# Layer 3's first product on eight cores: halves of x3 stacked in 128 rows, against 64-row halves in pairs

### Which function is being tuned?

```python
x = x + L0(x)     # per-entry 32x32 channel mix
x = x + L1(x)     # rank-16 adapter pair over the 512 steps
x = x + L2(x)     # gated MLP 512 -> 1376 -> 512 with rank-16 adapters
x = x + L3(x)     # per-entry channel MLP 32 -> 64 -> 32:

xm = x * cmask[:, :, None]
h = einsum('bct,bch->bht', xm, W_sess[session_ids]) + b_sess[session_ids][:, :, None]
h = gelu(h)
out = einsum('bht,hs->bst', h, W2) + b2[None, :, None]
return out * tmask[:, None, :]
```

### What was edited?

64-row matmuls in pairs.

Layer 3's weights are held once for each group (`w3h`, `w3l`: one 128x128 tile for each of 4 groups, where there were 8), so 4 gathers, 4 roundings and 4 low parts take the place of 8 each in layer 2's time. x3 is split into two plain tiles, `x3h` and `x3l`, with one operation on 128 partitions each in place of two on 64. `layer3_a` makes three passes of 64-row matmuls for each half; the two halves take turns, from partitions 0 to 63 and 64 to 127, and write to two different banks of PSUM. The last part's two halves therefore move to other banks than before, with two waits ahead of them. The high passes wait only for the rounding.

```diff
-        w3h, w3l = place("w3h", [P, 2 * G, P], R32), place("w3l", [P, 2 * G, P], R32)
+        w3h, w3l = place("w3h", [P, G, P], R32), place("w3l", [P, G, P], R32)
-        x3s = place("x3s", [P, 2, 2, T], R32)
+        x3h, x3l = place("x3h", [P, 2, T], R32), place("x3l", [P, 2, T], R32)
 def hidden(n, h):
-    if n < G - 1:
-        return [[turn[0], turn[1]], [turn[2], rank]][n % 2][h][:]
     w = PARTS[n][2]
-    return (rank if n == LATE else turn[2])[:, h * w:(h + 1) * w]
+    if n == LATE:
+        return (xp[:, G - 2, 0:w] if h else turn[1][:, 0:w])
+    return [[turn[0], turn[1]], [turn[2], rank]][n % 2][h][:, 0:w]
 # ScalarE, x3_high(n)
-    copy(x3s[0:SIDE, g % 2, 0, t], src[0:SIDE], s_x3h)
-    copy(x3s[SIDE:P, g % 2, 1, t], src[SIDE:P], s_x3h)
+    copy(x3h[:, g % 2, t], src, s_x3h)
 # ScalarE, gelu(n)
-    act.wait_ge(s_hid, 2 * n + (h + 1 if n < G - 1 else 2))
+    act.wait_ge(s_hid, 2 * n + h + 1)
 # VectorE, x3_low(n)
-    dve.wait_ge(s_x3h, 2 * n + 1)
-    low(x3s[SIDE:P, g % 2, 0, t], src[0:SIDE], x3s[0:SIDE, g % 2, 0, t], s_x3l)
-    dve.wait_ge(s_x3h, 2 * n + 2)
-    low(x3s[0:SIDE, g % 2, 1, t], src[SIDE:P], x3s[SIDE:P, g % 2, 1, t], s_x3l)
+    dve.wait_ge(s_x3h, n + 1)
+    low(x3l[:, g % 2, t], src, x3h[:, g % 2, t], s_x3l)
 # TensorE, layer3_a(n)
-    if n >= 2:
+    if 2 <= n < LATE:
         pe.wait_ge(s_f1, before(n) + 1)
-    g = PARTS[n][0]
+    if n == LATE:
+        pe.wait_ge(s_gelu, 2 * 2 + 2)
+        pe.wait_ge(s_x3f, G - 1)
+    g, t = PARTS[n][0], steps_of(n)
+
+    def half_rows(h, stat, mov, first, last):
+        return mm(hidden(n, h), stat[side(h), g, :], mov[side(h), g % 2, t], first, last)
+
+    pe.wait_ge(s_x3h, n + 1)
     for h in range(2):
-        pe.wait_ge(s_x3l, 2 * n + h + 1)
-        mm(hidden(n, h), w3h[:, 2 * g + h, :], x3s[:, g % 2, h, steps_of(n)], True, False)
-        mm(hidden(n, h), w3l[:, 2 * g + h, :], x3s[:, g % 2, h, steps_of(n)], False, True).then_inc(s_hid, 1)
+        half_rows(h, w3h, x3h, True, False)
+    for h in range(2):
+        half_rows(h, w3l, x3h, False, False)
+    pe.wait_ge(s_x3l, n + 1)
+    for h in range(2):
+        half_rows(h, w3h, x3l, False, True).then_inc(s_hid, 1)
```

More of the change, by code:

```diff
@@ L57 @@
 B3_AT = 3
-I_C0, I_C3, I_C2, I_C1, I_LEN, I_SEQ, I_S, I_P3, I_P2, I_PD, I_CD = 0, 4, 12, 14, 30, 38, 42, 43, 44, 45, 46
+I_C0, I_C3, I_C2, I_C1, I_LEN, I_SEQ, I_S, I_P3, I_P2, I_PD, I_CD = 0, 4, 8, 10, 26, 30, 34, 35, 36, 37, 38
 I_KIND = I_CD + AS
@@ L131, in build_program @@
         idt = sb("idt", [P, NI + NK], I32)
-        idx3, idx2, idxd = sb("idx3", [P, 2 * G], I32), sb("idx2", [P, Q], I32), sb("idxd", [P, AS], I32)
+        idx3, idx2, idxd = sb("idx3", [P, G], I32), sb("idx2", [P, Q], I32), sb("idxd", [P, AS], I32)
         chosen1 = sb("chosen1", [P, NB], F32)
-        live = sb("live", [P, 2 * G], F32)
+        live = sb("live", [P, G], F32)
         seqf = sb("seqf", [P, G], F32)
@@ L170, in build_program @@
         place = at(at_l1)
-        w3raw, bdl = place("w3raw", [P, 2 * G, P], F32), place("bdl", [P, G, T], R32)
+        w3raw, bdl = place("w3raw", [P, G, P], F32), place("bdl", [P, G, T], R32)
         at_w0 = nc.sbuf_base
@@ L447, in _ @@
                 if c in (1, 2):
-                    for i in range(G * (c - 1), G * c):
+                    for i in range(Q * (c - 1), Q * c):
                         gather(w3raw[:, i, :], w3t, idx3, i, d_w3)
@@ L586, in _ @@
                 if c == B3_AT + 1:
-                    act.wait_ge(d_w3, 16 * 2 * G)
+                    act.wait_ge(d_w3, 16 * G)
                     act.wait_ge(s_btl, EARLY)
                     act.wait_ge(s_cols, 4)
-                    for i in range(2 * G):
+                    for i in range(G):
                         last = nc.scalar.activation(w3h[:, i, :], w3raw[:, i, :], ACT.Copy, scale=live[:, i:i + 1])
@@ L767, in _ @@
             t1_mask(1)
-            indices(idx3, I_C3, 2 * G, I_P3, CH * 2)
+            indices(idx3, I_C3, G, I_P3, CH * 2)
             indices(idxd, I_CD, AS, I_PD, RK * GB)
             t1_low(1)
-            nc.vector.tensor_scalar(live[:], idt[:, I_LEN:I_LEN + 2 * G], const(K_CH), None, ALU.is_gt).then_inc(s_cols, 1)
+            nc.vector.tensor_scalar(live[:], idt[:, I_LEN:I_LEN + G], const(K_CH), None, ALU.is_gt).then_inc(s_cols, 1)
             nc.vector.tensor_copy(seqf[:], idt[:, I_SEQ:I_SEQ + G]).then_inc(s_cols, 1)
@@ L1211, in integers @@
     by_group = lambda v: np.repeat(v.reshape(G, GB), CH, 1).T
-    by_side = lambda v: np.tile(np.repeat(v.reshape(2 * G, 2), CH, 1), (1, 2)).T
     ids = np.zeros((P, NI + NK), np.int32)
     ids[:, I_C0:I_C0 + G] = by_group(own("itok_B_0_15"))
-    ids[:, I_C3:I_C3 + 2 * G] = by_side(own("itok_B_0_7"))
+    ids[:, I_C3:I_C3 + G] = by_group(own("itok_B_0_7"))
     ids[:, I_C2:I_C2 + Q] = np.repeat(own("itok_B_2_6").reshape(Q, QB), RK, 1).T
     ids[:, I_C1:I_C1 + NB] = own("itok_B_3_7")[None, :]
-    ids[:, I_LEN:I_LEN + 2 * G] = by_side(own("_lenS"))
+    ids[:, I_LEN:I_LEN + G] = by_group(own("_lenS"))
     ids[:, I_SEQ:I_SEQ + G] = by_group(own("itok_B_2182_4065"))
```

### What did one profiled run look like?

The page is one execution under the profiler, slowest core; times in us unless marked ns, Lnnn a source line. Parts: engine busy times, 40 slices in busy tenths (PEclk is TensorE's granted clock), DMA queues, the critical chain, the costliest instruction groups (busy, mean ns, idle before and its releaser), DMA issues.

```text
span 160.8 us, 2621 instructions; the slowest of 8 cores (158.7 to 160.8 us)
## 1 busy us (share of the span) xinstructions
PE 150.6 (94%) x830; PEld 129.3 (80%) x830; DVE 87.3 (54%) x139; ACT 72.8 (45%) x122; POOL 69.6 (43%) x63
## 2 busy tenths in 40 slices
PE   5859899999799999999999999999999999999990
PEld 4749899888588888888888888888887888888950
DVE  1886536844375666608239732152430464959882
ACT  3034684557307446079833430443533104694660
POOL 3707148828897888230455230333323030035352
PEclk9999999999999999999999999999999999999997
DMA  4966847999999855241042041020000000000113
GB/s 125 181 165 152 220 154 214 252 287 355 312 230 297 324 95 171 58 138 62 7 130 65 0 114 49 4 49 2 0 2 0 4 0 0 0 0 4 65 65 130
DMA packets 6716, 18.02 MB, mean 112 GB/s; under 512 B 1216, under 2 KB 1616, under 8 KB 6448
## 3 DMA queue, kind: packets, MB, share of 16 engines
q1 hardware_dynamic: 4864, 11.46, 25.5%
q0 software_dynamic: 1696, 6.37, 13.3%
q10 hardware_dynamic: 144, 0.04, 0.2%
HBM read 16.81 MB, written 1.05 MB: 111 GB/s over the span
## 4 chain that ended last, share of the span: by engine, by line
PE 82%; DMA 6%; issue 3%; POOL 3%; ACT 2%; SPq 0%; DVE 0%; DVEq 0%; ACTq 0%; POOLq 0%
PE turn L904 49%; PE xp L904 23%; PE rank L904 8%; DMA xraw<-x 6%; POOL adraw L393 1%; PE xp L994 1%; POOL btl L409 1%; POOL actr L409 1%; PE turn L913 1%; ACT graw L622 1%; POOL gl L409 0%; ACT bth L481 0%; DVEq L100 0%; ACT agt L481 0%; ACT x3s L481 0%
## 5 line engine op out<-in xcount | busy, mean ns | idle before, releaser
L904 PE MATMUL turn<-xth,wgh 128*128 128x512 f32 (+1 forms) x88 | 34.6, 393 | 0.0
L904 PE MATMUL turn<-xth,wgl 128*128 128x512 f32 (+1 forms) x88 | 34.5, 392 | 0.0
L904 PE MATMUL turn<-xtl,wgh 128*128 128x512 f32 (+1 forms) x88 | 34.3, 390 | 0.0
L904 PE MATMUL xp<-wdh,actr 128*128 128x512 f32 (+3 forms) x98 | 28.2, 371 | 1.1 <-POOL actr L409 1.1
L670 DVE TENSOR_TENSOR actf<-turn,sil 128x512 f32<-128x512 f32 (+1 forms) x11 | 7.6, 692 | 39.4 <-PE turn L904 39.4
L409 POOL TENSOR_TENSOR actr<-actf,actr 128x512 fp32r<-128x512 f32 (+1 forms) x11 | 16.0, 1451 | 26.7 <-ACT actr L481 26.7
L409 POOL TENSOR_TENSOR btl<-btraw,bth 128x512 fp32r<-128x512 f32 (+1 forms) x11 | 14.4, 1312 | 23.1 <-ACT bth L481 23.0
L509 ACT ACTIVATE sil<-turn 128x512 f32<-128x512 f32 (+1 forms) x11 | 6.6, 597 | 31.5 <-PE turn L904 31.5
L904 PEld LDWEIGHTS xp<-wdh,actr 128*128 128x128 f32 (+1 forms) x98 | 17.3, 189 | 4.0 <-issue 1.2
L904 PEld LDWEIGHTS turn<-xtl,wgh 128*128 128x128 f32 (+1 forms) x88 | 16.3, 185 | 3.8
L904 PEld LDWEIGHTS turn<-xth,wgh 128*128 128x128 f32 (+1 forms) x88 | 16.4, 186 | 3.1
(11 more groups left out here) (141 smaller groups left out, 274.8 us busy)
## 6 DMA issues: line engine op xcount, KB each, us to landing
wgraw<-wgu_t SPq DMA_DIRECT2D x10, 512.0 KB
wdraw<-wd_t SPq DMA_DIRECT2D x10, 256.0 KB
xraw<-x SPq DMA_DIRECT2D x2, 512.0 KB, 7.2
out<-fo SPq DMA_DIRECT2D x3, 256.0 KB, 2.1
wgraw<-wgu_t SPq DMA_DIRECT2D x1, 384.0 KB
w0raw<-w0t SPq DMA_DIRECT2D x1, 272.0 KB, 2.9
b1raw<-b1t SPq DMA_DIRECT2D x1, 256.0 KB, 9.2
a1raw<-a1t SPq DMA_DIRECT2D x1, 256.0 KB, 9.3
```

The costliest lines, as they stand in the source:

```text
L904: return nc.tensor.matmul(dst, stat, mov, start=start, stop=stop, skip_group_check=True)
```

### What were the times without the change?

| | before |
|---|---|
| time, median of 3 runs | 162.65 us (161.72 to 163.37) |
| profiled execution | 162.36 us; span of its slowest core 160.8 us |
| spans of the eight cores | 158.7 to 160.8 us |
| TensorE busy | 150.6 us, 94% of the span |
| 24 to 137 us (layer 2) | TensorE 111.94 busy of 113 |
| 137 to 153 us (layer 3 among the last down products) | TensorE 16.00, VectorE 13.21, ScalarE 10.91, GpSimd 4.92 busy of 16 |
| 153 us to the end | TensorE 3.40, VectorE 4.34, ScalarE 2.17, GpSimd 2.61 |
| the chain of waits, share of the span | TensorE 82%, DMA 6%, issue 3%, GpSimd 3%, ScalarE 2% |

### Faster or slower?

Change in run time: +0.5%.

| | before | after |
|---|---|---|
| time, median of 22 runs each | 161.98 us | 162.63 us |
| ratio to before, 95% interval | | 1.005 (1.0031 to 1.0069) |
| profiled execution: spans of the cores | 158.7 to 160.8 us | 159.9 to 160.6 us |
| TensorE busy | 150.6 us | 151.2 us |
| VectorE, ScalarE, GpSimd busy | 87.3, 72.8, 69.6 us | 83.8, 69.3, 66.0 us |

The kernel became slower by 0.5%. All three other engines do less, and yet the kernel ends later. To find where the time went, four marks on each core's timeline divide the span.

The account below looks back on a forecast made before the run. The prediction took TensorE to bound the kernel until about 152 us and summed 162.65 - 0.8 (pairs) + 0.6 (changes of row count) - 0.4 (end) = 162.05, say 162.1 us. Its range was 160.9 to 163.6 us.

Parts of the forecast that it names:

- the pairs: Layer 3's parts 0 to 3: two 64-row matmuls run together, three slots for four, 0.8 us less in all.
- the changes of row count: Around the 64-row matmuls of four parts: going from 128 rows to fewer and back costs 0.15 us each, 0.6 us.
- -0.4 us at the end: Before the fourth part's gelu: one ScalarE rounding of 128 partitions for two of 64 takes about 0.4 us off.
- TensorE's matmuls count in full up to about 152 us: 137 to 153 us: TensorE is busy throughout; lighter ScalarE and VectorE work and four fewer gathers before 152 us gain nothing.
- The strongest rival forecast: Parts 0 to 3: pairs run serially, six slots for four, +1.6 us, 164.4 us; slower by over 1%: 0.16.

### Why was the prediction wrong?

The forecast was 162.1 us from a median of 162.65 us, a gain of 0.5 us; measured was a loss of 0.5%, 161.98 to 162.63 us in the medians of all runs. That 162.63 us lies near the forecast and inside the range of 160.9 to 163.6 us is luck: the forecast was counted from a median of three runs that was 0.7 us higher than that of all, and its direction was wrong. In what follows, a slot is the distance between the starts of two 128-row matmuls that follow each other, 0.23 us with 512 columns and 0.12 us with 256. The dense stretch is the time from the first product of layer 2's down adapter to its last, in which TensorE has layer 3's first products of parts 0 to 3 (groups 0, 1, 2 and the first half of group 3) among the last down products. The end is what follows, to the last matmul, with the last part. The dense stretch went from 16.48 to 17.18 us, the end from 4.89 to 5.31 us, each on all cores alike. Two costs make it: going from 128-row to 64-row matmuls and back costs 0.41 us each time, four times in the dense stretch; and the earlier splits at the end run into GpSimd, which turns a gain of 0.45 us into a loss of 0.42 us. The forecast's sum was -0.8 us for the pairs, +0.6 us for the changes of row count and -0.4 us at the end, -0.6 us in all; the two stretches together grew by 1.1 us. Of the 1.7 us between, the changes of row count are 1.06 us and the end 0.82 us, less a gain of 0.15 us that the sum did not have.

**TensorE's matmuls count in full up to about 152 us; the lighter work of the other engines there counts for nothing.** Right up to the end, which began about 151.5 us before and 150.5 us after. Layer 2's stretch took 107.18 us against 107.19, with half of layer 3's weight tiles to gather and split, and the dense stretch changed only by what TensorE's own steps explain.

**A pair of 64-row matmuls takes the place of one.** Right, and shown. The two of a pair start within 0.01 us, and the next pair follows 0.23 us later; with 128 rows in all six matmuls, twice the weight tiles for it and the rest left alone, the dense stretch took 17.95 us against 17.18. The Trainium skill's page "TensorEngine Tiling (Array Packing)", section "Key Properties", says that different tiles can execute in parallel; this trace agrees. The strongest rival forecast, six slots one after another and 164.4 us, is out.

**Each part pays 0.15 us for the change of row count.** This is the first step that failed: the way there and back costs 0.41 us, nearly three times as much. Two measurements give it. With parts 2 and 3 side by side, so that TensorE changes three times instead of four, the dense stretch fell from 17.18 to 16.77 us. And from the kernel with 128 rows throughout, the pairs save three slots for each part, 3 x 3 x 0.23 + 3 x 0.12 = 2.43 us, but the stretch shortened by 0.77 us; the 1.66 us between are 0.41 us for each of four parts. The timeline shows of what it is made: 0.09 us ahead of the first matmul of the new row count, 0.11 us between it and the second, and the same on the way back. The forecast had 0.35 us in its hands, read around a single 16-row matmul, and took less than half of it without a reason: that row is already a whole way there and back, with the small matmul's own time in it, and was close. The steps in that trace are the same: 0.21 us from the last 256-column matmul to the small one, 0.09 us over a slot, and behind it 0.57 us for two of 512 columns, 0.11 us over two slots. The Trainium skill's page "TensorEngine Tiling (Array Packing)", section "Key Properties", says that a change of tiling mode drains the engine. This trace agrees in that every change has a price, 0.41 us there and back; what the engine does in that time it does not show.

So the dense stretch: before, the four parts cost four slots each and 0.14 us of small delays, whose cause was not looked for; after, three slots and 0.41 us. That is a saving of 0.81 + 0.14 us and a cost of 1.66 us, +0.71 us; measured +0.70 us.

**ScalarE's one rounding in place of two takes 0.4 us from the end.** This is the second step that failed. The rounding itself was right: it fell from 0.78 to 0.39 us, and part 3's gelu began 0.71 us after the adapter's last product instead of 1.25 us. But the forecast let the gain run through to the last matmul and put at nothing, without a reason, what VectorE and GpSimd do at that time: the end took 5.31 us and not 4.5. VectorE's rounding and low part of that gelu now overlapped two operations of GpSimd and took 0.95 and 0.92 us, where before they took 0.38 and 0.42 us. With GpSimd's residual of group 1 let run before, while VectorE is idle, they took 0.29 and 0.42 us, and the end 4.44 us: 0.45 us less than the 4.89 us of before, about as forecast, even with the last part's own change of row count in it. The kernel before was not run with its residual early; its trace leaves little to gain by that, for TensorE waited there for GpSimd's low part alone, 0.2 us, and GpSimd had been idle 0.73 us ahead of it, until ScalarE was done. With no 64-row matmul at all, but the residual where it was, the end was 5.30 us: the row count is not the cause. The Trainium skill's page "SBUF — State Buffer", section "Summary: rules for kernel authors", says that of certain VectorE operations and a GpSimd operation the second to issue blocks until the first has finished. The rounding agrees: begun 0.49 us into a GpSimd operation of 1.29 us, it took 0.66 us more than alone, and it ended 0.15 us after that operation, as it did in the kernel before (0.38 us) and with part 3's first product moved up (1.35 us). VectorE's low part of x3, with one operand in PSUM, took its usual 0.42 us beside the same operation.

Together, with three changes of row count in the dense stretch and the residual early, the kernel took 161.53 us, 0.9986 (0.996 to 1.0012) of before: the two costs, once both were reduced, account for the loss.

One difference is left between the stretches and the times. The stretches say +1.1 us on every core, the times +0.5 to +1.1 us (0.31% to 0.69%), in the medians +0.65 us. The cores' spans side with the stretches: over all cores of the 25 runs of before that were made beside the experiments the median span is 159.5 us, over those of the 22 runs after 160.55 us, 1.05 us more; the median time of those 25 runs is 161.77 us, 0.86 us below the 162.63 us of after. The time is that of the slowest core, and the start of layer 2 varied from 25.7 to 27.5 us between the cores of the profiled run before, and from 25.8 to 26.5 us after, so the cores of one run differ by as much as what is sought. What the last 0.2 us are was not tested.

### What carries over to other kernels?

Small-row matmuls in pairs do take one slot, but a round trip into the smaller row count cost 0.41 us here, nearly two slots of 512 columns: with three pairs between two changes, saving one slot, it does not pay. Small-row parts belong next to each other; here that took 0.41 us off the dense stretch, but it took 0.5 us off the kernel's time only with the residual early as well (162.02 to 161.53 us), and hardly any without (162.63 to 162.49 us). When an engine's work gets shorter, look at what its successor then meets: here VectorE came early into GpSimd's operations and the gain turned round, and moving one residual into an idle time of VectorE gave back 0.6 us. And read a change's price from the starts of its neighbours too: the chain's own row for the six matmuls said 0.90 us against 0.91.

### What did the runs show that was not expected?

- 96-row matmuls cost no change of row count: between the 96-row and the 128-row matmuls before, the step is a slot, 0.22 us.
- With the first product of part 3 moved up, two cores show a granted clock of 0.73 and 0.74 from 154 to 156 us, after TensorE had been busy 0.99 of the 2 us ahead; a third stayed at 1.00 after the same 0.99 us. On the first of them the last matmuls of 256 columns came 0.22 us apart, on the third 0.12 us: the lower and the higher of the two levels, 1.2 and 2.4 GHz. Why two fell and the third did not stays open.
